# Two routed low-rank layers on one core: final products on 128 rows, plain warm-up products, one row of ids spread by a product, x on both load queues, narrow weights in one tile

## The diff under test

1. `f1BT_lo` becomes 128 rows, rows 64 to 127 zeroed, and the second product of `y` takes all 128 rows of `mixedT`.
2. `warm` issues plain products instead of transposes; 10 ahead of c0B (8 before) and 2 behind it (3 before).
3. `ids0` is loaded as one row, converted by VectorE, and spread to 128 partitions by a product with `first_row`, whose row 0 is ones. `ids1` is loaded last and its bias made later.
4. x tiles 0 and 1 are loaded from ScalarE's queue, tiles 2 and 3 stay on SyncE's, right behind c0B.
5. `f1A`, `f1Wr`, `f0Wr`, `c1Wr` and `f0b` lie in one tile `rows_sb` of 88 rows, all loaded from SyncE's queue. Two banks of transposes replace one: 4 of 76 rows, then one of 88 and 3 of 84.

```diff
-            sp.dma_start(x_sb[:, 0:2, :], x_tok[:, 0:2, :]).then_inc(ld["x01"], 16)
...
-            act.dma_start(ids0_i[:, :], ids0.rearrange("(a b) -> a b", a=1).to_broadcast([P, NB])).then_inc(ld["ids"], 16)
-            act.dma_start(ids1_i[:, :], ids1.rearrange("(b a) -> b a", a=1)).then_inc(ld["ids"], 16)
-            act.dma_start(f0Wr_sb[:, :], f0Wr).then_inc(ld["router"], 16)
+            act.dma_start(x_sb[:, 0:2, :], x_tok[:, 0:2, :]).then_inc(ld["x01"], 16)
+            act.dma_start(ids0_i[:, :], ids0.rearrange("(a b) -> a b", a=1)).then_inc(ld["ids0"], 16)
...
+            dve.wait_ge(ld["ids0"], 16)
+            dve.wait_ge(setup_step, 4)
+            nc.vector.tensor_copy(ids0_f[0:1, :], ids0_i[:, :]).then_inc(ids0_ready, 1)
             low_T("c0B", c0BT[1][:, :, :], c0BT[0][:, :, :], ER)
...
-                    nc.tensor.transpose(wide[1][:, 0:P], ident[:, :], ident[:, :])
+                    nc.tensor.matmul(wide[1][:, 0:P], ident[:, :], ident[:, :], start=True, stop=True)
+
+            def spread_ids0():
+
+                pe.wait_ge(first_row_made, 1)
+                pe.wait_ge(ids0_ready, 1)
+                nc.tensor.matmul(wide[1][:, ids0_at:ids0_at + NB], first_row[:, :], ids0_f[:, :], start=True,
+                                 stop=True).then_inc(ids0_spread, 1)
...
-                    nc.tensor.matmul(b[:, :], mixedT[0:ER4, s], f1BT_lo[:, :], start=False, stop=True,
+                    nc.tensor.matmul(b[:, :], mixedT[:, s], f1BT_lo[:, :], start=False, stop=True,
                                      skip_group_check=True).then_inc(y_done, 1)
...
-            warm(8)
+            warm(10)
             pe.wait_ge(ld["c0B"], 16)
             done("c0B", transposes(fill("c0B"), C, lambda c: c0B_sb[:, c * P:(c + 1) * P]))
             for i in range(HALF):
                 if i % 2 == 0:
                     if i == 0:
-                        warm(3)
+                        spread_ids0()
+                        warm(2)
                     pe.wait_ge(ld[f"x{i}{i + 1}"], 16)
                 x_tile(i)
...
-            pe.wait_ge(ld["router"], 16)
-            pe.wait_ge(ld["small"], 32)
-            pe.wait_ge(ld["pp"], 32)
-            b = fill("small")
-            transposes(b, C, lambda j: o4(f0Wr_sb[:, :])[:, j, :])
-            transposes(b[:, WR_AT:B_AT], C, lambda c: c1Wr_sb[:, c * P:(c + 1) * P])
-            nc.tensor.transpose(b[:, B_AT:PP_AT], f0b_sb[:, :], ident[0:C, 0:C])
-            done("small", transposes(b[:, PP_AT:PP_AT + C * NPP], C, lambda j: o4(pp_sb[:, :])[:, j, :]))
+            pe.wait_ge(ld["rows"], 80)
+            done("small", transposes(fill("small"), C, lambda j: o4(rows_sb[0:NO4, :])[:, j, :]))
+            b = fill("rows")
+            nc.tensor.transpose(b[:, 0:NR], rows_sb[:, 0:P], ident[0:NR, 0:NR])
+            for c in range(1, C):
+                last = nc.tensor.transpose(b[:, c * NR:c * NR + B_AT], rows_sb[0:B_AT, c * P:(c + 1) * P], ident[0:B_AT, 0:B_AT])
+            done("rows", last)
```

More of the change, by code:

```diff
@@ L50, in adaln_ffn_two_layers @@
     NQ = ER + E + NPP
+    F0WR_AT, C1WR_AT, B_AT = NPP, NPP + E, NPP + 2 * E
+    NO4, NR = C1WR_AT, B_AT + C
     TPB = 2
@@ L58, in adaln_ffn_two_layers @@
              ["x0", "f0A", "x4", "x7", "c1A", "a1", "m0", "m1"],
-             ["x1", "fW0"], ["x2", "fW1"], ["fW2", "x6"], ["fW3", "f0B"]]
-    COPIED = ["f0A", "small", "f0B", "c1A", "f1B", "b0", "b1", "b2"]
+             ["x1", "fW0", "rows"], ["x2", "fW1"], ["fW2", "x6"], ["fW3", "f0B"]]
+    COPIED = ["f0A", "small", "rows", "f0B", "c1A", "f1B", "b0", "b1", "b2"]
     SPLITS = ["c0B", "x0", "x1", "x2", "x3", "fW0", "c0A", "fW1", "fW2", "fW3", "H0", "M1", "x4", "x5", "x6", "x7", "f0B", "a0", "H1", "f1B", "a1", "m0",
@@ L85, in adaln_ffn_two_layers @@
         f0A_sb = sb("f0A_sb", [P, D])
-        f0Wr_sb = sb("f0Wr_sb", [E, D])
-        f0b_sb = sb("f0b_sb", [C, P])
+        rows_sb = sb("rows_sb", [NR, D])
         f0B_sb = sb("f0B_sb", [P, E, C, R])
         c1W_sb = sb("c1W_sb", [P, C, D])
-        c1Wr_sb = sb("c1Wr_sb", [E, D])
         c1A_sb = sb("c1A_sb", [P, D])
         c1B_sb = sb("c1B_sb", [P, E, C, R])
-        pp_sb = sb("pp_sb", [NPP, D])
         f1B_sb = sb("f1B_sb", [P, E4, C, R])
-        ids0_i = sb("ids0_i", [P, NB], I32)
+        ids0_i = sb("ids0_i", [1, NB], I32)
         ids1_i = sb("ids1_i", [NB, 1], I32)
@@ L105, in adaln_ffn_two_layers @@
         ident = sb("ident", [P, P])
+        first_row = sb("first_row", [P, P])
         batch_of_token = sb("batch_of_token", [P, NB, S], BF16)
@@ L130, in adaln_ffn_two_layers @@
         f1BT_hi2 = sb("f1BT_hi2", [P, D], F32R)
-        f1BT_lo = sb("f1BT_lo", [ER4, D], F32R)
+        f1BT_lo = sb("f1BT_lo", [P, D], F32R)
         BT_full = sb("BT_full", [P, D])
@@ L158, in adaln_ffn_two_layers @@
         tbank = [bank("t0"), bank("t1"), *cbank]
-        ld = {k: sem("ld_" + k) for k in ("c0B", "x01", "x23", "xh1", "c0A", "f0W", "f0A", "small", "router", "ids",
-                                          "f0B", "c1W", "c1A", "c1B", "f1B", "pp")}
+        ld = {k: sem("ld_" + k) for k in ("c0B", "x01", "x23", "xh1", "c0A", "f0W", "f0A", "rows", "ids0", "ids1",
+                                          "f0B", "c1W", "c1A", "c1B", "f1B")}
         filled = [sem(f"filled{k}") for k in range(len(FILLS))]
@@ L166, in adaln_ffn_two_layers @@
         consts_made = sem("consts_made")
+        first_row_made = sem("first_row_made")
+        f1B_padded = sem("f1B_padded")
         repacked = sem("repacked")
@@ L170, in adaln_ffn_two_layers @@
         lang_ready = sem("lang_ready")
+        ids0_ready = sem("ids0_ready")
+        ids0_spread = sem("ids0_spread")
         h0_done = sem("h0_done")
@@ L237, in y_bank @@
             return [*wide, *cbank[0:3], *wide, cbank[0]][i]
-        WR_AT, B_AT, PP_AT = C * E, 2 * C * E, 2 * C * E + C
+        ids0_at = 2 * P
         block = ctx.enter_context(nc.Block())
@@ L250, in _ @@
             sp.dma_start(f0A_sb[:, :], er_rows(f0A)).then_inc(ld["f0A"], 16)
[L251 to L254, removed]
+            sp.dma_start(rows_sb[0:ER4, :], er_rows(f1A)).then_inc(ld["rows"], 16)
+            sp.dma_start(rows_sb[ER4:NPP, :], f1Wr).then_inc(ld["rows"], 16)
+            sp.dma_start(rows_sb[F0WR_AT:F0WR_AT + E, :], f0Wr).then_inc(ld["rows"], 16)
+            sp.dma_start(rows_sb[C1WR_AT:C1WR_AT + E, :], c1Wr).then_inc(ld["rows"], 16)
+            sp.dma_start(rows_sb[B_AT:NR, 0:P], f0b.rearrange("(c p) -> c p", p=P)).then_inc(ld["rows"], 16)
             sp.dma_start(x_sb[:, HALF:TILES, :], x_tok[:, HALF:TILES, :]).then_inc(ld["xh1"], 16)
@@ L260, in _ @@
             sp.dma_start(f1B_sb[:, :, :, :].rearrange("p e j r -> p e (j r)"), four_rows(f1B)).then_inc(ld["f1B"], 16)
+            sp.dma_start(ids1_i[:, :], ids1.rearrange("(b a) -> b a", a=1)).then_inc(ld["ids1"], 16)
             for i in range(TILES):
@@ L276, in _ @@
                                     pattern=[[-1, P]], channel_multiplier=1).then_inc(consts_made, 1)
+            nc.gpsimd.memset(first_row[:, :], 0.0).then_inc(pool_step, 1)
+            pool.wait_ge(pool_step, 2)
+            nc.gpsimd.memset(first_row[0:1, :], 1.0).then_inc(first_row_made, 1)
             nc.gpsimd.iota(part_i[:, :], pattern=[[0, 1]], base=0, channel_multiplier=1).then_inc(consts_made, 1)
@@ L280, in _ @@
             nc.gpsimd.memset(at_least[:, :, :], 0.0).then_inc(pool_step, 1)
-            pool.wait_ge(pool_step, 2)
+            pool.wait_ge(pool_step, 3)
             nc.gpsimd.affine_select(out=at_least[:, :, :], in_=at_least[:, :, :], compare_op=ALU.is_gt, fill=LEAST,
@@ L300, in _ @@
             nc.gpsimd.memset(batch_of_token[:, :, :], 0.0).then_inc(pool_step, 1)
-            pool.wait_ge(pool_step, 3)
+            pool.wait_ge(pool_step, 4)
             nc.gpsimd.affine_select(out=batch_of_token[:, :, :], in_=batch_of_token[:, :, :], compare_op=ALU.not_equal,
@@ L374, in _ @@
             free("f0A", nc.scalar.copy(f0T_narrow[:, :, 0:ER], cols(t, ER)))
[L375 to L379, removed]
+            t = cols(take("small"), NO4)
+            nc.scalar.copy(f0T_narrow[:, :, ER:N0], t[:, :, F0WR_AT:F0WR_AT + E])
+            free("small", nc.scalar.copy(ppT[:, :, :], t[:, :, 0:NPP]))
+            t = cols(take("rows"), NR)
+            nc.scalar.copy(bcol[:, :], t[:, 0, B_AT:NR])
+            free("rows", nc.scalar.copy(Q[:, :, ER:ER + E], t[:, :, C1WR_AT:C1WR_AT + E]))
             act.wait_ge(m1_wide_done, 1)
@@ L578, in _ @@
             nc.vector.memset(lang_bias[:, :], 0.0).then_inc(setup_step, 1)
+            nc.vector.memset(ids0_f[:, :], 0.0).then_inc(setup_step, 1)
+            nc.vector.memset(f1BT_lo[ER4:P, :].bitcast(F32), 0.0).then_inc(f1B_padded, 1)
             dve.wait_ge(consts_made, 3)
@@ L584, in _ @@
                 x_tile(i)
-            dve.wait_ge(ld["ids"], 32)
-            nc.vector.tensor_copy(ids0_f[:, :], ids0_i[:, :]).then_inc(setup_step, 1)
```

(17 more changed lines are left out.)

## What the kernel has to compute

```python
# layer 0: adapter chosen by ids0 (one of 8, rank 16), then a base product and 2 of 8 experts
Bx  = einsum('bni,bri->bnr', x, c0B[ids0]);  c = einsum('bnr,bor->bno', Bx, c0A[ids0])
g   = top2_renormalised(softmax(c @ f0Wr.T))
x1  = x + c @ f0W.T + f0b + einsum('ner,eor->no', einsum('nd,erd->ner', c, f0A) * g, f0B) * 2
# layer 1: logits with a bias of 5 on the expert ids1, then 2 of 4 experts
g1  = softmax_of_top2(x1 @ c1Wr.T + 5 * onehot(ids1))
m   = x1 @ c1W.T + 2 * lora(x1, c1A, g1, c1B)
out = x1 + sum_e softmax_of_top2(m @ f1Wr.T)[e] * (m @ f1A[e].T) @ f1B[e].T * 4
```

## Baseline

| | |
|---|---|
| time, median of 3 | 75.91 us (75.84 to 77.31) |
| span of the profiled execution | 74.2 us |
| TensorE products busy | 67.0 us, 90% |
| VectorE / ScalarE / GpSimd busy | 46.8 / 25.7 / 16.5 us |
| bytes read / written | 6.09 / 2.10 MB |
| first wait of TensorE, for the identity | 1.5 us |
| second wait of TensorE, for c0B | 2.4 us |
| load of c0B, issue to landing | 5.1 us |
| loads of x tiles 0-1 and 2-3, median | 6.7 us |

### Profiler output for the unedited kernel

The page is one execution under the profiler, slowest core; times in us unless marked ns, Lnnn a source line. Parts: engine busy times, 40 slices in busy tenths (PEclk is TensorE's granted clock), DMA queues, the critical chain, the costliest instruction groups (busy, mean ns, idle before and its releaser), DMA issues.

```text
span 74.2 us, 1139 instructions
## 1 busy us (share of the span) xinstructions
PE 67.0 (90%) x412; PEld 58.1 (78%) x412; DVE 46.8 (63%) x144; ACT 25.7 (35%) x55; POOL 16.5 (22%) x24
## 2 busy tenths in 40 slices
PE   1808999999999999999999999999999999999930
PEld 1607999998899998788889999878999986577400
DVE  1000389499639979970778755897888888385120
ACT  0601471398072249380093002103003032952630
POOL 5100000999995996300000000000000000000000
PEclk9999999999999999999999999999999999999985
DMA  1369999999990000000000000000000000193275
GB/s 9 108 173 403 402 327 266 308 430 375 282 198 12 0 0 0 0 0 9 0 0 0 4 0 0 0 0 0 0 0 9 0 0 0 64 360 141 84 295 187
DMA packets 7300, 8.24 MB, mean 111 GB/s; under 512 B 4136, under 2 KB 4140, under 8 KB 7168
## 3 DMA queue, kind: packets, MB, share of 16 engines
q1 hardware_dynamic: 7088, 8.15, 34.3%
q10 hardware_dynamic: 208, 0.03, 0.2%
HBM read 6.09 MB, written 2.10 MB: 110 GB/s over the span
## 4 chain that ended last, share of the span: by engine, by line
PE 74%; DVE 11%; DMA 7%; ACT 3%; issue 1%; DVEq 0%
PE c L734 15%; PE t L655 11%; DMA c0B_sb<-in_L_cond_B_dram 7%; PE w L665 5%; PE w L669 5%; PE w L673 5%; PE c L655 5%; PE c L751 3%; DVE xTs_lo L452 3%; PE c L665 3%; PE c L673 3%; PE c L669 3%; PE w L762 2%; PE c L762 2%; PE c L772 2%; PE w L772 2%
## 5 line engine op out<-in xcount | busy, mean ns | idle before, releaser
L734 PE MATMUL c<-Q,xT 128*128 128x204 f32 x64 | 11.7, 337 | 0.0
L293 POOL TENSOR_TENSOR xT<-xTs_hi,xTs_lo 128x512 f32<-128x512 f32 x8 | 11.0, 1396 | 0.8 <-DVE xTs_lo L452 0.7
L734 PEld LDWEIGHTS c<-Q,xT 128*128 128x128 f32 x64 | 10.9, 190 | 0.1
L541 DVE SCALAR_TENSOR_TENSOR gated<-picked,inv,c 128x128 f32<-128x128 f32 (+1 forms) x24 | 6.4, 321 | 0.3
L323 ACT ACTIVATE expd<-shifted 128x32 f32<-128x32 f32 (+2 forms) x8 | 1.7, 219 | 12.4 <-DVE shifted L516 12.3
L554 DVE SCALAR_TENSOR_TENSOR xT<-c,bcol,xT 128x512 f32<-128x512 f32 x4 | 2.9, 747 | 2.6 <-PE c L673 2.6
L452 DVE TENSOR_TENSOR c0BT_lo<-t,c0BT_hi 128x512 fp32r<-128x512 f32 x1 | 0.7, 692 | 5.8 <-ACT c0BT_hi L364 5.8
L452 DVE TENSOR_TENSOR xTs_lo<-t,xTs_hi 128x512 fp32r<-128x512 f32 x5 | 3.3, 684 | 1.6 <-ACT xTs_hi L336 1.6
L701 PE MATMUL w<-ident 128*128 128x128 f32 x11 | 2.8, 426 | 1.5 <-POOL ident L275 1.5
L655 PE MATMUL t<-ident,gated 128*128 128x128 f32 (+1 forms) x24 | 4.1, 280 | 0.0
L554 DVE SCALAR_TENSOR_TENSOR xT<-w,bcol,xT 128x512 f32<-128x512 f32 x4 | 3.0, 748 | 1.4 <-PE w L673 1.4
(11 more groups left out here) (147 smaller groups left out, 158.2 us busy)
## 6 DMA issues: line engine op xcount, KB each, us to landing
out_dram<-out_sb SPq DMA_DIRECT2D x8, 256.0 KB, 2.0
x_sb<-in_x_dram SPq DMA_DIRECT2D x2, 512.0 KB, 6.7
f0W_sb<-in_L_ffn_W_base_dram SPq DMA_DIRECT2D x1, 1024.0 KB, 9.5
x_sb<-in_x_dram SPq DMA_DIRECT2D x1, 1024.0 KB, 7.5
c1W_sb<-in_L_cond_W_dram SPq DMA_DIRECT2D x1, 1024.0 KB, 9.7
c0B_sb<-in_L_cond_B_dram SPq DMA_DIRECT2D x1, 256.0 KB, 5.1
c0A_sb<-in_L_cond_A_dram SPq DMA_DIRECT2D x1, 256.0 KB, 10.4
f0A_sb<-in_L_ffn_A_dram SPq DMA_DIRECT2D x1, 256.0 KB, 10.3
```

The source lines that it names most:

```text
L293: nc.gpsimd.tensor_tensor(xT[:, :, s], xTs[0][:, :, s].bitcast(F32), xTs[1][:, :, s].bitcast(F32), ALU.add).then_inc(xT_ready, 1)
L541: last = nc.vector.scalar_tensor_tensor(out=gated[:, tiles[k], 0:e * R].rearrange("p (e r) -> p e r", r=R), in0=pk[:, k, :].unsqueeze(2).t ...
L734: nc.tensor.matmul(cbank[i // TPB][:, o:o + NQ], xT[:, c, i * P:(i + 1) * P], Q[:, c, :], start=(c == 0 and i % TPB == 0), stop=False, ski ...
```

## On the chip

Change in run time: -5.8%.

| | before | after |
|---|---|---|
| time, median | 76.61 us (75.84 to 77.41, 4 runs) | 71.89 us (71.03 to 73.19, 4 runs) |
| ratio, 95% interval | | 0.942 (0.928 to 0.955) |
| span of the profiled execution | 74.2 us | 71.4 us |
| load of c0B, issue to landing | 5.1 us | 2.9 us |
| first product `h0` starts (timeline) | 10.54 us | 9.06 us |

The account below looks back on a forecast made before the run. TensorE was taken to bound both places where the change acts, from the first weights' landing to the last output product except a middle stretch. 75.9 - 2.0 - 0.4 - 0.4 = 73.1 us, range 71.8 to 74.4.

Parts of the forecast that it names:

- closing products: 16 last output products on TensorE: 12 follow a row-count change that drains it, 12 x 0.19 = 2.3 us, 2.0 counted.
- The start: TensorE's wait for c0B until 5.9 us and the transposes after it: 0.4 us of gain taken in the mean.
- Narrow weights: Seventeen small transposes on TensorE from 15.55 us become twelve at 0.11 each: 0.6 us less, 0.4 counted.
- the ids row as a risk: Row behind x on ScalarE's queue, spread product and two warm-up products ahead of first x transposes: about 0.4 us later.
- plain products and on loads from two queues: At the front, plain products raising the clock sooner would bring 1 us; sharing two queues may move c0B either way.
- the two levels of the clock: TensorE's transposes step by 0.21 us until 10.3 and by 0.11 after, the 1.2 and 2.4 GHz level.
- a clock raised sooner: At the front, if plain products raised TensorE's clock sooner, 1 us would come, then loads of x would bind.

## Review

### Why the prediction was right, and where it was not

**Outcome.** 73.1 us was forecast, in a range of 71.8 to 74.4, and 71.89 us was measured, 0.1 us inside the lower bound. The direction held. The gain was 4.7 us by the medians (76.61 to 71.89) and 4.4 by the ratio, where 2.8 were forecast. The closing products were read rightly. The start was given the wrong cause and the wrong size, and that the range held all the same is owed to its width.

**Main cause.** The gain has two parts of about the same size. One is the closing products on 128 rows (2.2 us by the shortest runs, 75.52 to 73.33, when done alone). The other, which the forecast did not see, is the load of the ids as one row in place of a broadcast to 128 partitions: done alone in the kernel before it took 2.3 us off the shortest run (75.42 to 73.16; ratio 0.975, 0.964 to 0.986, which is 1.9 us), and with the broadcast put back into the changed kernel the shortest run went from 71.03 to 73.87. Between 2.5 and 3.5 us the two kernels with the row that are shown here moved 232 and 311 GB/s, those with the broadcast 107 and 77, though only 16 KB were broadcast. The views are by windows: start:end, length, busy us of TensorE, its weight loads, VectorE, ScalarE and GpSimd, granted clock, DMA share, GB/s. The kernel before:

```profile
2.50:3.50 1.00, 0.99 (x5) 0.59 (x3) 0.00 (x0) 1.00 (x1) 0.00 (x0) 1.00 0.32 107
3.50:4.50 1.00, 0.00 (x0) 0.00 (x0) 0.00 (x0) 0.07 (x1) 0.00 (x0) 1.00 0.71 144
...
5.50:6.50 1.00, 0.57 (x3) 0.57 (x4) 0.00 (x0) 0.00 (x0) 0.00 (x0) 1.00 1.02 392
```

The same with the row alone:

```profile
2.50:3.50 1.00, 1.00 (x6) 0.69 (x5) 0.11 (x1) 0.83 (x1) 0.08 (x1) 1.00 0.74 232
3.50:4.50 1.00, 1.00 (x6) 1.00 (x7) 0.00 (x0) 0.00 (x0) 0.00 (x0) 1.00 0.95 350
```

The changed kernel with the broadcast put back:

```profile
2.50:3.50 1.00, 1.00 (x7) 1.00 (x6) 0.00 (x0) 0.43 (x1) 0.08 (x1) 1.00 0.23 77
```

The changed kernel:

```profile
2.50:3.50 1.00, 1.00 (x7) 1.00 (x6) 0.00 (x0) 0.62 (x1) 0.08 (x1) 1.00 0.97 311
```

With the broadcast gone c0B lands at 3.3 to 3.7 us in place of 5.4 to 6.0, and x follows. With the row alone TensorE has work without a pause from 1.5 us to the x tiles, and their transposes step by 0.11 us, the 2.4 GHz level, from 5.3 us and not only from 10.3. One load thus gave two things, data sooner and the clock sooner.

**Closing products: right.** The reading was that changing between 128 and 64 rows drains TensorE, 12 times 0.19 us = 2.3 us, of which 2.0 would reach the end, since stores come closer together. Done alone it took 1.8 us off the median (77.22 to 75.41) and 2.2 off the shortest run; on TensorE the stretch shrank from 9.35 to 6.85 us, 2.5 us, and 0.5 us was given back between the last copy and the end of the last store. With 128 rows everywhere both products of a pair step by 0.23 us. This agrees with the Trainium skill, "TensorEngine Tiling (Array Packing)", section "Key Properties", by which a change of tiling mode drains the engine.

**Narrow weights: about right, not run alone.** 0.6 us less was forecast for seventeen small transposes turned into twelve, 0.4 of it counted. That reading miscounts: four of the seventeen, and four of the twelve, are the 128 x 128 transposes of `f0A`, so thirteen of narrow weights became eight; the difference of five is the same. With those of `f0A` they took 1.99 us in the chain before (1.30 + 0.06 + 0.63) and 0.92 + 0.08 + 0.22 = 1.22 us in the chain of the changed kernel with x on one queue: 0.8 us less. What of it reaches the end was not isolated. The kernel with the row and the longer warm-up, but with the old closing products, narrow weights and order of x, took 2.7 us more than the changed kernel by the shortest runs (73.71 and 71.03); 2.2 of that are the closing products, which leaves 0.5.

**The start: 0.4 us forecast, 1.4 to 2.3 by the runs, most of the miss.** The row alone gave 1.9 to 2.3 us, and the longer warm-up beside it lost 0 to 0.5. Three steps of the forecast failed.

- The prediction took the ids row as a risk: it would stand behind x on ScalarE's queue and hold up the x transposes by 0.4 us. The row was converted at 4.86 us, a microsecond before c0B's transposes. The spread product took 0.14 us in the chain and the warm-up behind it 0.53, together 0.67 us where the three warm-up transposes before took 0.64: nothing was lost. That c0B's 5.1 us was caused by a broadcast on the other queue was not asked, though the profile had the sign of it: the DMA engines were 71% busy at 144 GB/s, and at 392 GB/s once the broadcast had landed.
- It put the gain, if one came, on plain products and on loads from two queues. Neither carries it. The changed kernel took 71.89 us (shortest run 71.03); with transposes as the warm-up, as many instructions long, 71.42 us (71.07); with x back on one queue 71.73 us (70.83).
- It saw the two levels of the clock, but not that TensorE's pause from 3.5 to 5.9 us, for the late c0B, was what kept it at the lower one. The kernel before with only the longer warm-up filled that pause and was at 2.4 GHz by 6 us. Its first product started 0.95 us sooner and then the loads of x were waited for, as the prediction had said of a clock raised sooner; 0.5 us of it reached the time (shortest runs 75.52 and 74.99). Next to the early loads the same warm-up gained nothing (74.11 us against 73.71).

**The sum.** The parts, by ratios, medians or shortest runs: the row 1.9 to 2.3, the closing products 1.8 to 2.2, the narrow weights 0 to 0.8, the longer warm-up beside the row -0.5 to 0. That is 3.2 to 5.3 us, and the whole change gave 5.8%, 4.4 us.

**What stays open.** How a broadcast of 128 short reads holds up another queue inside the DMA engines is not shown; only that it does. No run separates the shortness of the reads from their common source.

### What to carry to other kernels

Before you warm up TensorE for longer, ask why its first data is late: a tiny load whose source is repeated over the partitions can cost the large loads beside it 2 us, also on another queue, and one row plus a product with a row of ones spreads it for 0.14 us. Once the data is early, cut the warm-up to what fits before it: here it ran to 6.16 us although c0B had landed at 3.6. And where products of 128 and of fewer rows alternate, pad the small one with zeros: here both then took 0.23 us, in place of 0.42 us each behind a change.

### What the runs showed of the hardware

- **Kind of warm-up.** Twenty transposes of 128 x 128 and nothing else brought TensorE from steps of 0.21 us to 0.11 by 5.3 us; ten plain products, of two instructions each, did so only after 6 us in the changed kernel's profiled execution, but by 5.4 us in that with x on one queue, so the moment varies with one and the same warm-up, and why is open. The Trainium skill, "TensorE: Matmul & The Clock Gate", section "Part 4: PE-mode transpose", says that transposes don't count as busy for the clock in the same way; here the trace disagrees, and the measurement decides. The granted clock read 1.00 in these stretches at either level: the length of the steps shows the level, not that column.
- **VectorE beside GpSimd.** Steps on 128 x 32 elements took 1.29 and 1.22 us beside running 128 x 512 sums on GpSimd, and 0.18 and 0.19 us with GpSimd kept back; the time did not follow (shortest runs 71.03 and 71.04 us). This agrees with the Trainium skill, "SBUF — State Buffer", section "Who interferes with whom": the two engines share a pair of ports, and one can block the other for a whole instruction.
- **Stores.** With the closing products at 0.23 us the last store ended 3.0 us behind the last copy, in place of 2.5, in the closing change alone as in the whole.
